# First-layer FFN of a fused two-layer transformer: weight high parts by casting DMAs, some relus on VectorE and roundings on ScalarE, all gating on ScalarE

## The chip, the cores and the metric

One Trainium2 chip, eight cores. Each core runs the same program on two of sixteen batch elements of 256 tokens; nothing is exchanged between cores. The metric is the device time in microseconds of the slowest core.

## What is computed

```
x = x + 0.5 * ffn0(layernorm(x));  x = x + attn0(layernorm(x));  x = x + 0.5 * ffn0(layernorm(x))
x = x + 0.5 * ffn1(layernorm(x));  x = x + attn1(layernorm(x));  x = x + 0.5 * ffn1(layernorm(x))

def ffn0(x):                       # 8 experts of width 512, top 2, one shared expert; x: (T, 128)
    probs = softmax(x @ router_w.T)
    topk_p, topk_i = top_k(probs, 2);  combine[t, topk_i] = topk_p / sum(topk_p)
    mlp = lambda x, fc, proj: square(relu(x @ fc.T)) @ proj.T
    return sum(mlp(x, w_fc[e], w_proj[e]) * combine[:, e] for e in range(8)) + mlp(x, shared_fc, shared_proj)
```

attn0 and attn1 are sliding-window attentions with 16 heads, ffn1 a mixture of 64 experts with silu. The change is about ffn0, which is called twice with the same weights, and about how all weights get their high parts.

## The kernel before

The five engines are programmed by hand, each with its own queue that runs in order; they meet through semaphores. Every product of fp32 matrices is made of three fp32r matmuls (`three`, L1280 to L1282): each operand is held as a rounded high part (`hi`) and the rest (`lo = value - hi`), and hi x hi, hi x lo and lo x hi are added. So each weight and each activation needs one rounding and one subtraction before TensorE can use it.

`PHASES` is F0, A0, F0, F1, A1, F1, and each phase has two items, one for each batch element. An F0 item is 18 units (`NU0`): two units of the shared expert, then four pairs of experts with four units each. In unit c

- PE multiplies up (`up`, 6 matmuls of 256 columns) into one of three PSUM banks (`UPB = 3`; unit c waits until the relu of unit c-3 has read its bank), turns the gated tokens of a later pair (`turn_xe`, units 0, 3, 6, 10), and multiplies down for unit c-5 (`LAG = 5`, 6 matmuls);
- ACT does the relu (r_f from the bank, L741), the square (h_f, L749), and for pairs of experts the rounding of the turned tokens (xehi, L731);
- POOL rounds h_f to hhi (L614), and DVE subtracts to hlo (L1107). DVE also makes xelo (L1100).

The gates are applied before the experts, not after: relu and square are homogeneous, so a token's square-rooted gate is multiplied into its normalized x (`gated_x`). For a pair q of experts that is four instructions of 128x128; POOL makes the two of the first expert (L601) and ACT the two of the second (L719). They are queued after the square of units 0, 1, 3 and 7 (`GATED_X`); pair 0 of the second item is queued in unit 15 of the first. DVE computes the gates in units 11 to 14 of the item before (`GATE_DVE`, 17 steps); the last, `gate`, is L1037. `TAKES` says which engine does what in which unit; r_f and h_f have four buffers each, hhi and hlo six.

The weights come in as 29 pieces of up to 128x768 in four stage buffers (SP's DMAs, L531; a stage buffer is loaded again once the piece's lo is made). For each piece ACT (`BY_ACT`, 11 pieces, L791) or POOL (18 pieces, L580) rounds to hi, and DVE subtracts to lo two units later (L939). Pieces 0 to 11 are the FFN's own weights and are split in its first item, 12 to 15 are A0's in the second item, 16 to 26 are F1's in the third and fourth item, and 27 and 28 are A1's in F1. F1 does not start until the last of its pieces has its lo.

In the second item of a phase, and in the item after it, DVE has other work between its subtractions: in unit 5 it adds the finished product to x (`x_add`, L979, after PE has turned it back) and computes the statistics of the next item (L950 to L959), in unit 7 the normalized xn (L964).

Of the kernel before, what the change touches and what calls it, by code (L numbers as in the profile page):

```python
# [256 lines left out]
def build(nc, x_in, w0_in, router_in, wqkv_in, wout_in, w1_in, bias1_in, const_in, sel_in,  # L257
          wa1_in, bqk1_in, wo1_in, brow1_in, out):
    with ExitStack() as ctx:
# [151 lines left out]
        w_lo = sem("w_lo")  # L411
        probs_zeroed = sem("probs_zeroed")
# [21 lines left out]
        act_made = Made("act", {"act": sem("act_by_act")})  # L434
# [4 lines left out]
        xe_ready = Signal(sem("xe_ready"), F0=PAIRS)  # L439
# [52 lines left out]
        pieces, piece_at = [], {}  # L492

        def add_pieces(dram, hi, lo, cols, when):
            first = len(pieces)
            for n, c in enumerate(range(0, cols, PIECE)):
                size = min(PIECE, cols - c)
                piece_at.setdefault(when(n), []).append(len(pieces))
                pieces.append((dram[:, c:c + size], hi[:, c:c + size], lo[:, c:c + size], size))
# [7 lines left out]
        PA0 = add_pieces(wqkv_in, wqkv_hi[:], wqkv_lo[:], 3 * HEADS * DH0, lambda n: (0, 1, 3 + 3 * n))  # L507
        P1 = add_pieces(w1_in, flat(w1hi), flat(w1lo), NC1 * 256, lambda n: (2, (3 + 3 * n) // NU0, (3 + 3 * n) % NU0))
        PA1 = add_pieces(wa1_in, wa1_hi[:], wa1_lo[:], 1024 + P, lambda n: (3, 0, 8 + 4 * n))


        BY_ACT = [0, 2, 5, 8, 11] + [i for i in range(*P1) if (i - P1[0]) % 2 == 0]

        def hi_split(i):

            if i in BY_ACT:
                return w_hi_by_act, BY_ACT.index(i) + 1
            return w_hi, i + 1 - sum(k < i for k in BY_ACT)

# [42 lines left out]
        def _(pool):  # L562
# [4 lines left out]
            def pieces_hi(ph, it, step):  # L567

                for i in piece_at.get((ph, it, step), ()):
                    if i in BY_ACT:  # L570
                        continue
                    _, hi, _, n = pieces[i]
                    pool.wait_ge(dma_stage[i % STAGES], 16 * (i // STAGES + 1))
# [6 lines left out]
                    nc.gpsimd.tensor_scalar(hi, stage[:, i % STAGES, 0:n], 1.0, 1.0, ALU.mult, ALU.mult).then_inc(w_hi, 1)  # L580
# [11 lines left out]

            def gated_x(ph, it, q):

                if q == 0:
                    pool.wait_ge(gate_dve.sem, gate_dve.at(ph, it, gate_dve.per["F0"]))

                if xe_turned.past(ph, it, q - 1):
                    pool.wait_ge(xe_turned.sem, xe_turned.at(ph, it, q - 1))
# [83 lines left out]
        def _(act):  # L683
# [28 lines left out]
            def gated_x(ph, it, q):  # L712
# [1066 lines left out]
```

## Time and profile before

| | us |
|---|---|
| median of 3 runs (418.89 to 419.5) | 419.25 |
| the profiled execution | 419.76 |
| its span, slowest core (the eight: 413.4 to 418.0) | 418.0 |
| busy PE, DVE, ACT, POOL | 364.0, 298.2, 294.8, 210.3 |

The profiled execution's time is that of the whole program; the span runs from the first to the last instruction of the slowest core, core 1, to which all rows below belong. A busy PE is not a PE at its peak, since its matmuls are pipelined. Successive instructions of one engine overlap a little in the records (an instruction of 0.69 us can be followed 0.60 us after its start), so the distance between two starts is the better measure of what an instruction costs its engine.

### The profile page before, as it was taken

The page shows a single profiled execution, that of the slowest core. Times are in us where ns is not written, and L with a number is a line of the kernel's source. Part 1 is how long each engine was busy: PE and PEld are TensorE (multiplying, and loading weights), DVE is VectorE, ACT ScalarE, POOL GpSimd, SP SyncE. Part 2 cuts the span into 40 slices and gives each one's busy share as a digit, 9 for nine tenths or more (in the row PEclk, how much of TensorE's full clock was granted, in tenths as well). Part 3 has the DMA queues.
Part 4 walks back from the last instruction along what each step waited for, and adds up shares of the span by engine and source line. Part 5 has one row for each costly group of instructions (what it writes and reads, how often), then busy time and mean ns, then how long its engine had stood idle before and what let it go on. Part 6 is the DMA issues. An engine that isn't in the chain of part 4 may idle for free.

```text
span 418.0 us, 8626 instructions; the slowest of 8 cores (413.4 to 418.0 us)
## 1 busy us (share of the span) xinstructions
PE 364.0 (87%) x2868; PEld 320.9 (77%) x2868; DVE 298.2 (71%) x882; ACT 294.8 (71%) x708; POOL 210.3 (50%) x314
## 2 busy tenths in 40 slices
PE   2399889999999889887996998999799989798996
PEld 2298789986777569877996897989567657797995
DVE  4689879836566647986795878855768855868753
ACT  2588689767875549876894676666879965586772
POOL 2679578624444428875661255055558650134153
PEclk9999999999999999996998998999979999999999
DMA  7627402200000001212200100000000000000000
GB/s 170 182 78 196 127 0 77 78 0 2 2 2 2 2 1 41 66 49 75 72 26 0 28 2 0 2 0 2 2 2 2 0 2 2 0 2 0 14 2 13
DMA packets 7998, 13.80 MB, mean 33 GB/s; under 512 B 1329, under 2 KB 4274, under 8 KB 7954
## 3 DMA queue, kind: packets, MB, share of 16 engines
q1 hardware_dynamic: 7954, 13.26, 11.4%
q8 instruction: 23, 0.38, 0.4%
q14 instruction: 21, 0.17, 0.1%
HBM read 12.99 MB, written 0.26 MB: 32 GB/s over the span
## 4 chain that ended last, share of the span: by engine, by line
PE 50%; DVE 22%; issue 11%; POOL 9%; ACT 5%; DMA 2%; SPq 1%; DVEq 0%; POOLq 0%; ACTq 0%
PE bank L1280 11%; PE bank L1281 10%; PE bank L1282 10%; DVE hlo L1107 5%; PE bank L1616 4%; POOL hhi L614 4%; DVE h_f L1155 3%; PE bank L1639 3%; PE bank L1487 2%; PE bank L1605 2%; POOL xe L601 2%; PE bank L1582 2%; DMA stage<-in_w 2%; DVE xn L964 2%; PE bank L1607 2%
## 5 line engine op out<-in xcount | busy, mean ns | idle before, releaser
L741 ACT ACTIVATE r_f<-bank 128x512 f32<-128x512 f32 (+1 forms) x140 | 81.9, 585 | 19.9 <-PE bank L1282 18.8
L1107 DVE TENSOR_TENSOR hlo<-h_f,hhi 128x512 fp32r<-128x512 f32 (+1 forms) x108 | 84.5, 796 | 14.1 <-POOL hhi L614 12.1
L614 POOL TENSOR_SCALAR hhi<-h_f 128x512 fp32r<-128x512 f32 x72 | 60.6, 845 | 28.7 <-ACT h_f L749 27.6
L668 POOL TENSOR_SCALAR probs<-probs,rsums 128x128 f32<-128x128 f32 (+1 forms) x128 | 51.1, 412 | 44.0 <-DVE rsums L1198 43.8
L1155 DVE TENSOR_TENSOR h_f<-bank,r_f 128x512 f32<-128x512 f32 x64 | 43.9, 689 | 37.3 <-PE bank L1487 34.3
L617 POOL TENSOR_TENSOR hlo<-h_f,hhi 128x512 fp32r<-128x512 f32 x32 | 42.1, 1318 | 50.5 <-ACT hhi L757 50.5
L847 ACT ACTIVATE probs<-masked,negmax 128x128 f32<-128x128 f32 (+1 forms) x128 | 53.5, 421 | 19.1 <-DVE negmax L1184 18.6
L757 ACT ACTIVATE hhi<-h_f 128x512 fp32r<-128x512 f32 (+1 forms) x68 | 42.0, 618 | 34.8 <-DVE h_f L1155 33.9
L1184 DVE CUSTOM_DVE_ANT_0 masked<-bank,consts 128x128 f32<-128x128 f32 (+1 forms) x128 | 36.0, 319 | 34.8 <-PE bank L1607 34.3
L1280 PE MATMUL bank<-xehi,w0hi 128*128 128x256 f32 x128 | 39.4, 308 | 10.3 <-DVE xelo L1100 8.1
L749 ACT ACTIVATE h_f<-r_f 128x512 f32<-128x512 f32 x72 | 45.4, 632 | 2.3 <-DVE hlo L1107 0.6
L1280 PE MATMUL bank<-hhi,w0hi 128*128 128x256 f32 x144 | 42.9, 298 | 0.8 <-ACT acc_sb L695 0.8
L1280 PE MATMUL bank<-xthi,w1hi 128*128 128x256 f32 x132 | 39.6, 300 | 4.1 <-DVE w1lo L939 4.1
L1280 PE MATMUL bank<-hhi,w1hi 128*128 128x256 f32 x132 | 42.1, 319 | 0.8 <-ACT acc_sb L695 0.8
L1281 PE MATMUL bank<-hlo,w0hi 128*128 128x256 f32 x144 | 41.0, 285 | 0.0
L1282 PE MATMUL bank<-hhi,w0lo 128*128 128x256 f32 x144 | 41.0, 285 | 0.0
L1281 PE MATMUL bank<-xtlo,w1hi 128*128 128x256 f32 x132 | 38.2, 289 | 0.0
L1282 PE MATMUL bank<-xthi,w1lo 128*128 128x256 f32 x132 | 37.9, 287 | 0.0
L585 POOL TENSOR_TENSOR rstd<-var,nhalf 128x2 f32<-128x2 f32 x12 | 10.5, 877 | 53.2 <-DVE var L959 53.2
L1282 PE MATMUL bank<-xehi,w0lo 128*128 128x256 f32 x128 | 37.2, 291 | 0.0
L1281 PE MATMUL bank<-xelo,w0hi 128*128 128x256 f32 x128 | 37.2, 291 | 0.0
L1281 PE MATMUL bank<-hlo,w1hi 128*128 128x256 f32 x132 | 36.8, 279 | 0.0
(164 smaller groups left out, 1065.7 us busy)
## 6 DMA issues: line engine op xcount, KB each, us to landing
stage<-in_w SPq DMA_DIRECT2D x23, 384.0 KB, 3.3
stage<-in_wqkv SPq DMA_DIRECT2D x4, 384.0 KB, 4.3
wout<-in_wout SPq DMA_DIRECT2D x1, 512.0 KB, 6.4
sel<-in_sel SPq DMA_DIRECT2D x1, 384.0 KB, 7.6
stage<-in_wa SPq DMA_DIRECT2D x1, 384.0 KB, 3.1
x<-in_x SPq DMA_DIRECT2D x2, 128.0 KB, 5.1
wo<-in_wo SPq DMA_DIRECT2D x1, 256.0 KB
out<-x SPq DMA_DIRECT2D x2, 128.0 KB, 2.3
```

The source lines that it names most:

```text
L614: nc.gpsimd.tensor_scalar(hi, h, 1.0, 1.0, ALU.mult, ALU.mult).then_inc(hi_made.by(g), 1)
L617: nc.gpsimd.tensor_tensor(lo, h, hi.bitcast(F32), ALU.subtract).then_inc(lo_made.by(g), 1)
L668: ins = nc.gpsimd.tensor_scalar(p, p, rsums[:, u % PR, t:t + 1], 1.0, ALU.mult, ALU.mult)
L741: nc.scalar.activation(r_f[:, g % RR, 0:n], bank[g % UPB][:, 0:n], func).then_inc(act_made.by(g), 1)
L749: nc.scalar.activation(h_f[:, g % HR, :], r_f[:, g % RR, :], ACT.Square).then_inc(h_made.by(g), 1)
L757: nc.scalar.activation(hhi[:, g % RING, 0:n], h_f[:, g % HR, 0:n], ACT.Copy).then_inc(hi_made.by(g), 1)
L847: ins = nc.scalar.activation(dst, src, ACT.Exp, bias=negmax[:, u % PR, t:t + 1], scale=-1.0, accum_out=sums[:, u % PR, t:t + 1])
L1107: nc.vector.tensor_tensor(hlo[:, g % RING, 0:n], h_f[:, g % HR, 0:n], hhi[:, g % RING, 0:n].bitcast(F32), ALU.subtract).then_inc(lo_made.b ...
L1155: ins = nc.vector.tensor_tensor(h, bank[gate_bank(ph, it, c)][:], r, ALU.mult)
L1280: nc.tensor.matmul(o, whi, vhi, start=start, stop=False)
L1281: nc.tensor.matmul(o, whi, vlo, start=False, stop=False)
L1282: return nc.tensor.matmul(o, wlo, vhi, start=False, stop=stop)
```

## The change

Four parts.

1. Pieces 4 to 28 get their high part by a DMA that casts fp32 to fp32r on the way from HBM (L596 in the new numbering). POOL issues it; pieces 1 and 3 stay on POOL and 0 and 2 on ACT. SP still loads every piece into its stage buffer for DVE's subtraction, which now waits for both. The issue stands two units earlier than the rounding did in the first item (not before unit 0), one unit earlier for F1's pieces and in the same unit for the others; DVE's subtractions stay in the same units, except A0's and A1's, which come one unit later.
2. In units 5, 10 and 15 of each F0 item DVE does the relu (L1159, ahead of the subtraction of the unit before), and ACT the rounding to hhi (after the relu of the next unit).
3. ACT does all four gating instructions of a pair; `xe_ready` is gone.
4. For these three units ACT has no relu and POOL no rounding.

```diff
+RELU_BY_DVE = (5, 10, 15)
 def takes(kind, c):
     if kind == "F1":
         return dict(act="act", h="dve", hi="act", lo="pool" if c in POOL_LO else "dve")
+    if c in RELU_BY_DVE:
+        return dict(act="dve", h="act", hi="act", lo="dve")
     return dict(act="act", h="act", hi="pool", lo="dve")
...
-        P0 = add_pieces(w0_in, flat(w0hi), flat(w0lo), NC0 * 256, lambda n: (0, 0, -1 if n < STAGES else CPP * n // 2 - 5))
-        P1 = add_pieces(w1_in, flat(w1hi), flat(w1lo), NC1 * 256, lambda n: (2, (3 + 3 * n) // NU0, (3 + 3 * n) % NU0))
-        BY_ACT = [0, 2, 5, 8, 11] + [i for i in range(*P1) if (i - P1[0]) % 2 == 0]
+        P0 = add_pieces(w0_in, flat(w0hi), flat(w0lo), NC0 * 256, lambda n: (0, 0, -1 if n < STAGES else max(0, CPP * n // 2 - 7)),
+                        lambda n: -99 if n < STAGES else min(4, CPP * n // 2 - 3))
+        P1 = add_pieces(w1_in, flat(w1hi), flat(w1lo), NC1 * 256, lambda n: (2, (2 + 3 * n) // NU0, (2 + 3 * n) % NU0), lambda n: 3)
+        BY_ACT = [0, 2]
+        BY_DMA = list(range(STAGES, len(pieces)))
...
+                    if i in BY_DMA:
+                        if i - len(dma_hi) in BY_DMA:
+                            pool.wait_ge(w_lo, i - len(dma_hi) + 1)
+                        nc.gpsimd.dma_start(hi, dram).then_inc(hi_split(i)[0], 16)
...
-                for j in range(BT):
-                    ins = nc.scalar.activation(xe[:, q % 2, 1, j, :], xn[:, it, j, :], ACT.Identity,
-                                               scale=gate[:, it, j, 2 * q + 1:2 * q + 2])
+                for e in range(2):
+                    for j in range(BT):
+                        ins = nc.scalar.activation(xe[:, q % 2, e, j, :], xn[:, it, j, :], ACT.Identity,
+                                                   scale=gate[:, it, j, 2 * q + e:2 * q + e + 1])
                 ins.then_inc(xe_by_act.sem, 1)
...
-                    if ph == 0 or it or c >= len(A_ACTS):
+                    if c not in RELU_BY_DVE and (ph == 0 or it or c >= len(A_ACTS)):
                         act_of(ph, it, c, ACT.Relu)
...
                         xe_hi_of(ph, it, TURN_XE[c])
+                    if c - 1 in RELU_BY_DVE:
+                        hi_of(ph, it, c - 1)
                     square_of(ph, it, c)
...
                         xe_lo_of(ph, it, TURN_XE[c - 1])
+                    if c in RELU_BY_DVE:
+                        relu_of(ph, it, c)
                     if c >= 1:
                         lo_of(ph, it, c - 1)
...
+            def relu_of(ph, it, c):
+                g = slot(ph, it, c)
+                dve.wait_ge(up_done.sem, up_done.at(ph, it, c + 1))
+                dve.wait_ge(*h_made.at(g - RR))
+                nc.vector.tensor_scalar(r_f[:, g % RR, :], bank[g % UPB][:], 0.0, None, ALU.max).then_inc(act_made.by(g), 1)
...
             def turn_xe(ph, it, q):
-                pe.wait_ge(xe_ready.sem, xe_ready.at(ph, it, q + 1))
                 pe.wait_ge(xe_by_act.sem, xe_by_act.at(ph, it, q + 1))
```

ACT's queue from unit 14 of the first item to the rounding of the second item's first pair, before. The two xe gate that pair; the relu r_f ahead of it is unit 15's.

```order
L741 ACTIVATE r_f<-bank 128x512
L749 ACTIVATE h_f<-r_f 128x512
L741 ACTIVATE r_f<-bank 128x512
L749 ACTIVATE h_f<-r_f 128x512
L719 ACTIVATE xe<-xn,gate 128x128 x2
L741 ACTIVATE r_f<-bank 128x512
L749 ACTIVATE h_f<-r_f 128x512
L741 ACTIVATE r_f<-bank 128x512
L749 ACTIVATE h_f<-r_f 128x512
L741 ACTIVATE r_f<-bank 128x512
L731 ACTIVATE xehi<-bank 128x512
```

The same in the changed kernel:

```order
L745 ACTIVATE r_f<-bank 128x512
L753 ACTIVATE h_f<-r_f 128x512 x2
L723 ACTIVATE xe<-xn,gate 128x128 x4
L745 ACTIVATE r_f<-bank 128x512
L761 ACTIVATE hhi<-h_f 128x512
L753 ACTIVATE h_f<-r_f 128x512
L745 ACTIVATE r_f<-bank 128x512
L753 ACTIVATE h_f<-r_f 128x512
L745 ACTIVATE r_f<-bank 128x512
L735 ACTIVATE xehi<-bank 128x512
```

Unit 15's relu is gone, its square is the second of the `x2` and stands ahead of the gating; the gating has four instructions, and the rounding of unit 15 stands after the relu of unit 16.

DVE's queue at the same place, in the changed kernel, from the last steps of the gates on:

```order
L1041 TENSOR_TENSOR g_m<-g_m,g_sq 128x16
L1043 TENSOR_TENSOR g_m<-g_m,g_sq 128x16
L1045 TENSOR_TENSOR gate<-g_m 128x16
L1115 TENSOR_TENSOR hlo<-h_f,hhi 128x512
L1159 TENSOR_SCALAR r_f<-bank 128x512
L1115 TENSOR_TENSOR hlo<-h_f,hhi 128x512 x4
L1108 TENSOR_TENSOR xelo<-bank,xehi 128x512
```

L1159 is the relu of unit 15; before, five hlo stood between gate and xelo and no relu.

DVE's queue in units 4 to 6 of the second item, before and then in the changed kernel:

```order
L1100 TENSOR_TENSOR xelo<-bank,xehi 128x512
L1107 TENSOR_TENSOR hlo<-h_f,hhi 128x512
L939 TENSOR_TENSOR wqkv_lo<-stage,wqkv_hi 128x768
L979 SCALAR_TENSOR_TENSOR x<-bank,x 128x256
L950 BN_STATS stats<-x 128x6 x2
L955 BN_AGGR mv<-stats 128x2 x2
L959 TENSOR_SCALAR var<-mv 128x2
L1107 TENSOR_TENSOR hlo<-h_f,hhi 128x512 x2
```

```order
L1108 TENSOR_TENSOR xelo<-bank,xehi 128x512
L1115 TENSOR_TENSOR hlo<-h_f,hhi 128x512
L987 SCALAR_TENSOR_TENSOR x<-bank,x 128x256
L958 BN_STATS stats<-x 128x6 x2
L963 BN_AGGR mv<-stats 128x2 x2
L967 TENSOR_SCALAR var<-mv 128x2
L1159 TENSOR_SCALAR r_f<-bank 128x512
L1115 TENSOR_TENSOR hlo<-h_f,hhi 128x512
L947 TENSOR_TENSOR wqkv_lo<-stage,wqkv_hi 128x768
L1115 TENSOR_TENSOR hlo<-h_f,hhi 128x512
```

The relu of unit 5 stands behind the addition to x and the statistics, and wqkv_lo comes one unit later.

## Rows read from the trace of the kernel before

**Rows 1.** The four F0 items: us; engines' busy (instructions), clock, DMA share, GB/s.

```profile
20.40:49.50 29.10, 26.58 (x192) 25.35 (x193) 26.66 (x55) 21.49 (x42) 21.45 (x24) 1.00 0.52 145
49.50:86.90 37.40, 35.30 (x293) 34.58 (x292) 28.21 (x40) 30.47 (x58) 26.14 (x34) 1.00 0.15 44
156.90:190.80 33.90, 27.63 (x220) 26.09 (x220) 28.92 (x59) 28.01 (x56) 28.51 (x35) 0.98 0.19 59
190.80:223.20 32.40, 27.94 (x212) 27.56 (x212) 26.77 (x54) 26.58 (x47) 18.67 (x24) 0.91 0.15 44
```

**Rows 2.** PE's waits over the whole span: us in total, times, longest us.

```profile
PE bank L1280 <- DVE xelo L1100: 8.1, 6, 3.1
PE bank L1327 <- POOL xe L601: 6.7, 3, 4.7
PE bank L1280 <- DVE w1lo L939: 4.1, 1, 4.1
```

**Rows 3.** DVE's groups, 49.5 to 80 us: busy us, mean ns | idle before.

```profile
L1107 DVE TENSOR_TENSOR hlo<-h_f,hhi 128x512 fp32r<-128x512 f32 x21 | 18.6, 918 | 4.0 <-POOL hhi L614 4.0
```

**Rows 4.** DVE's timeline in the second item: start us, us.

```profile
57.77 1.30 DVE L1107 TENSOR_TENSOR hlo<-h_f,hhi 128x512 fp32r<-128x512 f32 x1 [0.64 <-POOL hhi L614]
60.28 0.69 DVE L1107 TENSOR_TENSOR hlo<-h_f,hhi 128x512 fp32r<-128x512 f32 x1 [0.61 <-POOL hhi L614]
```

**Rows 5.** ACT's groups, 49.5 to 80 us; and its weight copies, 156.9 to 190.8.

```profile
L741 ACT ACTIVATE r_f<-bank 128x512 f32<-128x512 f32 x20 | 11.9, 594 | 2.9 <-PE bank L1282 2.0
...
L791 ACT ACTIVATE w1hi<-stage 128x768 fp32r<-128x768 f32 x3 | 2.5, 828 | 0.0
```

**Rows 6.** POOL's groups, 49.5 to 80 us.

```profile
L614 POOL TENSOR_SCALAR hhi<-h_f 128x512 fp32r<-128x512 f32 x20 | 16.5, 824 | 5.1 <-ACT h_f L749 4.2 <-PE bank L1282 0.7
L601 POOL TENSOR_SCALAR xe<-xn,gate 128x128 f32<-128x128 f32 x8 | 4.7, 598 | 1.4 <-DVE gate L1037 1.4
L580 POOL TENSOR_SCALAR wqkv_hi<-stage 128x768 fp32r<-128x768 f32 x4 | 3.7, 937 | 0.0
```

**Rows 7.** ACT's timeline at the step from the first to the second item.

```profile
49.09 0.70 ACT L719 ACTIVATE xe<-xn,gate 128x128 f32<-128x128 f32 x2 [2.70 <-DVE gate L1037]
49.70 0.58 ACT L741 ACTIVATE r_f<-bank 128x512 f32<-128x512 f32 x1
...
50.84 0.58 ACT L741 ACTIVATE r_f<-bank 128x512 f32<-128x512 f32 x1
...
52.47 0.59 ACT L731 ACTIVATE xehi<-bank 128x512 fp32r<-128x512 f32 x1
```

**Rows 8.** DVE's timeline at the same step.

```profile
48.88 0.17 DVE L1037 TENSOR_TENSOR gate<-g_m 128x16 f32<-128x16 f32 x1
...
54.02 0.68 DVE L1100 TENSOR_TENSOR xelo<-bank,xehi 128x512 fp32r<-128x512 f32 x1
```

**Rows 9.** DVE's timeline in unit 5 of the second item.

```profile
62.18 0.41 DVE L979 SCALAR_TENSOR_TENSOR x<-bank,x 128x256 f32<-128x256 f32 x1
...
63.43 0.17 DVE L959 TENSOR_SCALAR var<-mv 128x2 f32<-128x2 f32 x1
```

**Rows 10.** ACT's timeline in the second item: unit 5's square, two later relus.

```profile
61.32 0.63 ACT L749 ACTIVATE h_f<-r_f 128x512 f32<-128x512 f32 x1
...
75.27 0.60 ACT L741 ACTIVATE r_f<-bank 128x512 f32<-128x512 f32 x1
...
76.69 0.60 ACT L741 ACTIVATE r_f<-bank 128x512 f32<-128x512 f32 x1
```

**Rows 11.** DVE's timeline at the end of the fourth item.

```profile
220.59 1.70 DVE L1107 TENSOR_TENSOR hlo<-h_f,hhi 128x512 fp32r<-128x512 f32 x2
222.21 0.94 DVE L939 TENSOR_TENSOR w1lo<-stage,w1hi 128x768 fp32r<-128x768 f32 x1
```

**Rows 12.** POOL's timeline: the first pair's gating.

```profile
15.56 2.14 POOL L601 TENSOR_SCALAR xe<-xn,gate 128x128 f32<-128x128 f32 x2 [0.73 <-DVE gate L1037]
```

**Rows 13.** DMA issues of SP over the span: count, KB each, median us to landing.

```profile
stage<-in_w SPq DMA_DIRECT2D x23, 384.0 KB, 3.3
stage<-in_wqkv SPq DMA_DIRECT2D x4, 384.0 KB, 4.3
```

More of the change, by code:

```diff
@@ L411, in build @@
         w_lo = sem("w_lo")
+        dma_hi = [sem(f"dma_hi{i}") for i in range(4)]
         probs_zeroed = sem("probs_zeroed")
@@ L489, in width, with add_pieces @@
             return N * len(chunks_of(PHASES[ph], c))
-        pieces, piece_at = [], {}
-        def add_pieces(dram, hi, lo, cols, when):
+        pieces, piece_at, lo_at = [], {}, {}
+        def add_pieces(dram, hi, lo, cols, when, later):
             first = len(pieces)
@@ L497, in add_pieces @@
                 size = min(PIECE, cols - c)
-                piece_at.setdefault(when(n), []).append(len(pieces))
+                ph, it, step = when(n)
+                piece_at.setdefault((ph, it, step), []).append(len(pieces))
+                it, step = divmod(UNITS[PHASES[ph]] * it + step + later(n), UNITS[PHASES[ph]])
+                lo_at.setdefault((ph, it, step), []).append(len(pieces))
                 pieces.append((dram[:, c:c + size], hi[:, c:c + size], lo[:, c:c + size], size))
@@ L517, in hi_split @@
                 return w_hi_by_act, BY_ACT.index(i) + 1
+            if i in BY_DMA:
+                n = BY_DMA.index(i)
+                return dma_hi[n % len(dma_hi)], 16 * (n // len(dma_hi) + 1)
             return w_hi, i + 1 - sum(k < i for k in BY_ACT)
@@ L571, in pieces_hi @@
                         continue
-                    _, hi, _, n = pieces[i]
-                    pool.wait_ge(dma_stage[i % STAGES], 16 * (i // STAGES + 1))
+                    dram, hi, _, n = pieces[i]
+                    if i not in BY_DMA:
+                        pool.wait_ge(dma_stage[i % STAGES], 16 * (i // STAGES + 1))
                     if i in range(*P1):
@@ L591, in sqrt_of @@
                                         phalf[:], ALU.pow).then_inc(gate_sqrt.sem, 1)
[L593 to L599, printed above, removed]
-                for j in range(BT):
-                    ins = nc.gpsimd.tensor_scalar(xe[:, q % 2, 0, j, :], xn[:, it, j, :],
-                                                  gate[:, it, j, 2 * q:2 * q + 1], 1.0, ALU.mult, ALU.mult)
-                ins.then_inc(xe_ready.sem, 1)
             def parts_of_unit(ph, it, c):
@@ L622, in ffn_item @@
                     pieces_hi(ph, it, c)
-                    if PHASES[ph] == "F0":
-                        for item, q in gated_at(it, c):
-                            gated_x(ph, item, q)
                     if c == 6 and (ph, it) == (3, 0):
@@ L931, in pieces_lo @@
             def pieces_lo(ph, it, step):
-                for i in piece_at.get((ph, it, step - 2 if step >= 2 else -2), ()):
+                for i in lo_at.get((ph, it, step), ()):
                     piece_lo(i)
@@ L938, in piece_lo @@
                 dve.wait_ge(*hi_split(i))
+                if i in BY_DMA:
+                    dve.wait_ge(dma_stage[i % STAGES], 16 * (i // STAGES + 1))
                 nc.vector.tensor_tensor(lo, stage[:, i % STAGES, 0:n], hi.bitcast(F32), ALU.subtract).then_inc(w_lo, 1)
```

12 lines of the change are left out of this document (6 added, 6 removed).

## Prediction

> **What bounds the kernel now.** I read the views in this order: busy time by stretch, TensorE's waits, the groups of one stretch by engine, and the timelines of ACT and DVE at three places. The first layer's FFN runs twice, as four items in the stretches of [rows 1]: together 132.8 us of the 418.0 us span. The reader should see that no engine idles in them: of each stretch PE is busy 82 to 94%, DVE 75 to 92%, ACT 74 to 83% and POOL 58 to 84%, so none can take work for nothing. Only the second item (49.5 to 86.9) is close to TensorE's own pace: its units follow each other every 1.41 us, which the relus at 75.27 and 76.69 show [rows 10]. The other items lose time to DVE: PE waits 8.1 us for xelo and 4.1 us for the last w1lo, and 6.7 us for POOL's xe [rows 2].
>
> DVE is late partly because of POOL. An hlo subtraction that reads two tiles in SBUF takes 0.69 us when POOL is idle and 1.30 us when both are at it [rows 4]; the next instruction starts about 0.08 us before the end of the last, so I count 0.60 us for one alone. The mean is 0.918 us for 21 of them in 30.5 us [rows 3]. That is 21 x 0.30 = 6.3 us lost in one stretch, or some 0.3 us a unit.
>
> **The change, part by part.**
>
> *Gating by ACT.* A pair's gating is four ACT instructions where ACT did two and POOL two. Two of them take 0.70 us, with 0.61 to the start of the next instruction [rows 7], 0.30 each, so each of the 16 pairs costs ACT 0.6 us more: 2.4 us an item. POOL loses 16 x 2 x 0.6 = 19 us of work, reading by [rows 6]. At the start of the program POOL's two take 2.14 us [rows 12], ACT's four would take 0.70 + 0.61 = 1.31: -0.8 us on the path, since PE waits for them there.
>
> *Relu and rounding in units 5, 10, 15.* ACT gives a relu (0.594 us, [rows 5]) and takes a copy of the same size: 0. POOL loses 12 roundings of 0.824 us [rows 6], 9.9 us. DVE gains 12 relus; no row shows that one, so it lies between the 0.60 us of a subtraction alone and the 0.918 us mean. I take 0.6, as a bank and no second SBUF tile is read, like xelo with 0.68 [rows 8]. That is 7.2 us on DVE, 1.8 us an item.
>
> *Casting DMAs.* Nine ACT copies of 128x768 go (three in the first item, six in the third and fourth; 0.828 us each [rows 5], 0.75 to the next instruction, so 2.2 and 4.5 us), and 16 on POOL at 0.937 us [rows 6], 15 us. POOL issues 25 DMAs instead. What an issue costs POOL no row shows: as a lower bound 0.1 us, as an upper one 1.5 us; I take 1.0, near the copy it replaces, so POOL is 10 us worse off by this part, which the 29 us of the two parts above cover. From the ninth piece on an issue also waits for the w lo of four pieces before, which DVE has in its queue two units ahead of POOL's place, and POOL's hhi stand behind it; DVE is about one unit behind POOL, so I count 0, and its lag is what would make it more. Their landing is unknown too: a plain load of the same 384 KB lands 3.3 us after its issue, or 4.3 [rows 13]. A piece is read by DVE four units after POOL's issue in the first item and three in the others, 4.2 to 5.6 us at 1.41 us a unit, plus DVE's lag, so I count 0, with an upper end of 1 us a piece for the eight pieces of the first item, where the DMA share is already 0.52 and its traffic grows from 145 to about 250 GB/s. By the Trainium skill (DMA: Bandwidth & Descriptors, "Anatomy of one DMA") one such transfer would take 2 us plus its bytes at 436 GB/s, an estimate of 2.9 us; the 0 above would stay by that too.
>
> Over the four items ACT takes on 9.8 us and gives up 6.7; DVE takes on 7.2 and gets back what POOL no longer holds up; POOL is relieved by 19 + 10 - 10 = 19 us. In totals that is a fair exchange. **What decides is the order**, at three places.
>
> *Place 1, the step from first to second item (and third to fourth).* The gates are ready at about 49.05 us. Before, ACT gates (49.09), does two relus and two squares, one more relu, and starts xehi at 52.47: 3.4 us [rows 7]. Now DVE's relu of unit 15 stands behind the gate and one hlo in DVE's queue, and ACT's square of unit 15, which waits for it, stands ahead of the gating. So: hlo 0.60, relu 0.60, square 0.63, four gatings 1.2, then relu, hhi, square, relu, square, relu at about 0.56 each, 3.4: 6.4 us. That is +3.0 us for xehi. Before, DVE then let xelo wait until 54.02 although xehi was made at 53.06 [rows 7, 8], so 0.9 of it was hidden: +2.1. From this the earlier gates go off: -0.8 of the start and about -1.3 of DVE's faster subtractions in the first item (half of 14 units x 0.3, less two relus, is 0.9; with fewer waits for POOL 1.3). First to second: about 0. Third to fourth: DVE was later still there, so nearly all of it is hidden, but ACT's late exponential of the gates adds: +1.
>
> *Place 2, unit 5 of the second and fourth items.* DVE's relu stands behind the addition to x at 62.18, which waits for PE, and the statistics that end at 63.60 [rows 9]. Relu ends at 64.1; ACT squared this unit at 61.32 [rows 10]. ACT is held 2.8 us. It then has 0.27 us a unit to spare (1.41 less the 1.14 between the relus at 49.70 and 50.84, [rows 7]) but four more gating instructions in unit 7 (0.6) and the copy in unit 6 (0.54). Its lag reaches 3.4 to 3.9 us at unit 8. PE may run ahead of a relu by three banks, 4.23 us from one up to the next on the same bank; the relu normally ends 1.5 us after that start, so 2.7 us of lag are free. Over: about 1.0 us, and again at units 10 and 15, where relu waits in DVE's queue: +1.0. The second item goes from 37.4 to about 39.4: +2. The fourth has waits of its own that take up half: +1.
>
> *Place 3, the end of the fourth item.* PE waits for the last w1lo, which DVE starts at 222.21 behind two hlo from 220.59 [rows 11]. Now relu 15 (0.6) comes ahead of these and the second hlo waits for ACT's square, relu and hhi, 0.63 + 0.58 + 0.55 = 1.8 us after that relu: 0.6 + 1.8 - 0.7 (the other hlo meanwhile) = +1.7; POOL's relief in this tail (hlo pair 1.70 us for 1.20) gives 0.7 back: +1.0.
>
> Sum: 0 + 1 + 2 + 1 + 1 = +5, less 1 us for DVE's relief in the fourth item that I have not otherwise counted: **+4 us** on the profiled execution's 419.76 us, 423.8. That execution is 0.5 us above the median of 419.25, so 423.3 against the median; I say 423. Unsure by about 4 us, as each place rests on how late DVE is.
>
> **Rivals.**
>
> *A: DVE's relief decides (faster).* POOL works 94.8 of the 132.8 us of [rows 1], and 19 + 10 + 15 = 44 us of that, all reading SBUF, go. If the 0.3 us a unit that DVE loses shrink in proportion, DVE gets back 44/95 of 72 x 0.3, 10 us, for 7.2 us of relus; it reaches units 5, 10 and 15 before ACT wants them, and a third of the 18.9 us of waits in [rows 2] goes: -6.3, 413. For it: [rows 4]. Against it: places 1 and 2 are order, not load. It decides from the point at which relu 5 ends within 2.7 us of its normal time. The clock would add to it: in 190.8 to 223.2 it was granted at 0.91, and the missing 0.09 of 32.4 us means 5.8 us at the lower of the two levels (1.2 for 2.4 GHz), behind the longest wait for xelo, worth 2.9 us if that wait goes. By the Trainium skill (SBUF — State Buffer, "Who interferes with whom") a VectorE instruction with two SBUF inputs is held up by a GpSimd instruction that reads SBUF, not by one that only writes it. By that rule the 25 issues hold DVE up nowhere, which gives this rival; were they to hold it up like the copies, DVE would get back 4 us for its 7 and the sum would be +7. Chance 0.32.
>
> *B: the casting DMAs come late (slower still).* Two transfers share each piece and POOL sends the second behind its own queue; DVE waits in order for it, then everything does. At 1 us a piece in the first item on top of the forecast: +8 to +10, 429. Against it: the share of 0.52 leaves room. By the Trainium skill (the same page, "SBUF: two separate sides") GpSimd cannot write descriptors while VectorE is in a two-port mode, which would make some issues longer; no row here shows it. Chance 0.12.
>
> *C: no difference.* The waits go into each other's slack. 419. Chance 0.10.
>
> **How the numbers follow.** The forecast has 0.46. Within 0.2% (0.8 us, about what a measurement can tell here) is C: 0.10. Slower is the forecast and B: 0.58. Faster is A: 0.32. The forecast's own range, by the unsure 4 us, is 419 to 427. To leave out no more than 2 in 10 it has to reach past A's centre and to B's: 412 to 429 us.
>
> **What would show it.** In the profile after: DVE's relu 5 of the second item ends 3 us or more after PE's product, and ACT's square behind it waits for DVE; an interval from gate to xehi of 6 us rather than 3.4; hlo means of 0.75 us for 0.92; PE waiting for ACT's or DVE's r_f in the second item, where it waits for none now; the casting DMAs' landing under 5 us. The forecast is wrong if DVE's relus come early, if PE's waits for xelo and w1lo shrink, or if DVE waits for DMAs.

## The result and the profile after

The changed kernel takes 428.9 us (median of 4 runs, 428.79 to 429.03) against 419.38 for the kernel before: ratio 1.0221, interval 1.0203 to 1.0239. It is slower by 9.5 us; the forecast was slower by 4. 428.9 lies beyond the forecast's own 419 to 427, and just inside the wider 412 to 429.

Where the 9.5 us lie is read from the same stretches as [rows 1]: from the first matmul of an item's xehi, or of the next item's xthi, to the next such start. Busy time by stretch, core 1 after:

```profile
19.67:50.99 31.32, 25.55 (x192) 24.32 (x193) 25.85 (x59) 19.15 (x41) 13.30 (x18) 0.95 0.90 231
50.99:93.35 42.36, 36.18 (x291) 34.62 (x292) 26.23 (x42) 32.40 (x69) 14.31 (x22) 1.00 0.27 76
163.43:198.26 34.83, 29.24 (x220) 27.63 (x220) 27.51 (x61) 26.86 (x60) 16.17 (x24) 0.95 0.42 118
198.26:232.24 33.98, 26.16 (x213) 25.13 (x213) 27.11 (x57) 25.14 (x53) 12.75 (x20) 0.98 0.38 108
```

Against [rows 1] the four items are longer by 2.2, 5.0, 0.9 and 1.6 us; the start (to 19.67) is 0.7 shorter, the rest of the program 1.0 shorter. Together that is 8.0, core 1's step from 418.0 to 426.0; the slowest core went from 418.0 to 427.2, and the medians of the two groups of four cores (dies) from 415.7 and 415.1 to:

```profile
die 0 (median of its cores): 425.6 us, clock 0.968
die 1 (median of its cores): 424.4 us, clock 0.972
```

Two things in these lines are as wanted: POOL's busy time in the four stretches went from 94.8 to 56.5 us, and DVE's fell although it has twelve relus more. Over the four stretches together no engine is busier than before. What grew is idle time. TensorE's clock explains little of it: on core 1 the granted clock went from 0.971 of 418.0 us to 0.968 of 426.0, so 12.1 and 13.6 us were missing (the share that was not granted times the span); the 1.5 us between them are the most that it can have cost. The waits of ACT name the rest. This view lists for core 1, from 19 to 240 us, the line that waited, what it waited for, us in total, times, the longest:

```profile
ACT h_f L753 <- DVE r_f L1159: 33.9, 12, 6.6
```

ACT's square stood 33.9 us, 2.8 us on average, for DVE's twelve relus. TensorE's waits in the same stretch, core 1 after:

```profile
PE bank L1297 <- DVE xelo L1108: 7.2, 7, 2.0
PE bank L1297 <- DVE w1lo L947: 5.7, 1, 5.7
PE bank L1297 <- DVE w0lo L947: 3.4, 2, 2.1
PE bank L1297 <- DVE r_f L1159: 3.2, 3, 2.2
PE bank L1297 <- ACT acc_sb L698: 2.6, 2, 1.5
PE bank L1343 <- ACT xe L723: 1.6, 2, 0.8
```

Before, in 20 to 240 us, xelo stood at 8.1, w1lo at 4.1, w0lo at 1.3, acc_sb at 1.1, and POOL's xe at:

```profile
PE bank L1327 <- POOL xe L601: 2.0, 2, 1.6
```

(The 6.7 of [rows 2] hold one more wait of 4.7 at the start of the program.) So the wait for POOL's xe has become one for ACT's, w1lo, w0lo and acc_sb (the finished product of the item before, which ACT copies out) have grown by 1.6, 2.1 and 1.5, and the wait for DVE's r_f is new.

The step from the first to the second item, ACT's timeline after (start us, us):

```profile
43.69 0.63 ACT L753 ACTIVATE h_f<-r_f 128x512 f32<-128x512 f32 x1
50.88 0.63 ACT L753 ACTIVATE h_f<-r_f 128x512 f32<-128x512 f32 x1 [6.56 <-DVE r_f L1159]
51.42 1.26 ACT L723 ACTIVATE xe<-xn,gate 128x128 f32<-128x128 f32 x4
...
55.73 0.59 ACT L735 ACTIVATE xehi<-bank 128x512 fp32r<-128x512 f32 x1
```

and DVE's:

```profile
43.10 0.96 DVE L947 TENSOR_TENSOR w0lo<-stage,w0hi 128x768 fp32r<-128x768 f32 x1 [2.13 <-DMA w0hi<-in_w]
...
49.47 0.17 DVE L1045 TENSOR_TENSOR gate<-g_m 128x16 f32<-128x16 f32 x1
49.56 0.68 DVE L1115 TENSOR_TENSOR hlo<-h_f,hhi 128x512 fp32r<-128x512 f32 x1
50.16 0.68 DVE L1159 TENSOR_SCALAR r_f<-bank 128x512 f32<-128x512 f32 x1
...
53.71 0.69 DVE L1115 TENSOR_TENSOR hlo<-h_f,hhi 128x512 fp32r<-128x512 f32 x1 [2.27 <-ACT hhi L761]
```

The reader should see the loop: DVE waits 2.13 us for a transfer, then computes the gates, and only then comes to relu 15, at 50.16; ACT has done nothing since 44.3 (its square of unit 15 needs relu 15); and DVE in turn waits 2.27 us for the rounding that ACT could not do. The end of the second item goes the same way. DVE's timeline there, then ACT's:

```profile
83.67 1.09 DVE L947 TENSOR_TENSOR wqkv_lo<-stage,wqkv_hi 128x768 fp32r<-128x768 f32 x1 [0.19 <-DMA wqkv_hi<-in_wqkv]
84.68 0.68 DVE L1159 TENSOR_SCALAR r_f<-bank 128x512 f32<-128x512 f32 x1
```

```profile
85.39 0.63 ACT L753 ACTIVATE h_f<-r_f 128x512 f32<-128x512 f32 x1 [2.61 <-DVE r_f L1159]
...
88.60 1.07 ACT L866 ACTIVATE qk<-bank 128x512 f32<-128x512 f32 x2
```

After this stop ACT has three squares, two relus and a rounding to do before the qk of the attention, for which PE waits (1.3 us, the row of its waits in 19 to 100 us):

```profile
PE bank L1297 <- ACT qk L866: 1.3, 1, 1.3
```

### The profile page after: what moved, and what is told of

It reads as the page before. It is cut to its first block, busy times and chain, and to the rows that moved or that the text cites. A ratio compares the mean times of both kernels' runs of the same rounds, so it can differ in the third digit from the quotient of the medians.

```text
span 427.2 us, 8644 instructions; the slowest of 8 cores (423.2 to 427.2 us)
## 1 busy us (share of the span) xinstructions
PE 366.0 (86%) x2868; PEld 321.3 (75%) x2868; DVE 295.2 (69%) x894; ACT 294.4 (69%) x731; POOL 170.2 (40%) x279
## 4 chain that ended last, share of the span: by engine, by line
PE 43%; DVE 23%; issue 15%; ACT 10%; POOL 4%; DMA 3%; SPq 1%; ACTq 0%; DVEq 0%; POOLq 0%
PE bank L1297 9%; PE bank L1298 8%; PE bank L1299 8%; PE bank L1632 4%; DVE hlo L1115 4%; DVE h_f L1172 3%; PE bank L1655 3%; PE bank L1503 2%; PE bank L1621 2%; PE bank L1598 2%; DVE masked L1201 2%; DVE r_f L1159 2%; DMA stage<-in_w 2%; ACT r_f L745 2%; PE bank L1623 2%
## 5 line engine op out<-in xcount | busy, mean ns | idle before, releaser
L1115 DVE TENSOR_TENSOR hlo<-h_f,hhi 128x512 fp32r<-128x512 f32 (+1 forms) x108 | 76.6, 715 | 24.2 <-ACT hhi L761 14.0
L745 ACT ACTIVATE r_f<-bank 128x512 f32<-128x512 f32 (+1 forms) x128 | 74.5, 582 | 10.3 <-PE bank L1299 10.1
L620 POOL TENSOR_SCALAR hhi<-h_f 128x512 fp32r<-128x512 f32 x60 | 41.5, 693 | 86.3 <-ACT h_f L753 85.7
L761 ACT ACTIVATE hhi<-h_f 128x512 fp32r<-128x512 f32 (+1 forms) x80 | 49.5, 619 | 33.5 <-DVE h_f L1172 32.6
L753 ACT ACTIVATE h_f<-r_f 128x512 f32<-128x512 f32 x72 | 45.3, 630 | 35.2 <-DVE r_f L1159 33.9
L1201 DVE CUSTOM_DVE_ANT_0 masked<-bank,consts 128x128 f32<-128x128 f32 (+1 forms) x128 | 36.0, 319 | 32.5 <-PE bank L1623 32.0
L1297 PEld LDWEIGHTS bank<-xehi,w0hi 128*128 128x128 f32 x128 | 25.9, 203 | 16.8 <-DVE xelo L1108 9.5
L1298 PE MATMUL bank<-xtlo,w1hi 128*128 128x256 f32 x132 | 37.7, 285 | 0.0
```

Of the source, the lines that this page charges most:

```text
L620: nc.gpsimd.tensor_scalar(hi, h, 1.0, 1.0, ALU.mult, ALU.mult).then_inc(hi_made.by(g), 1)
L745: nc.scalar.activation(r_f[:, g % RR, 0:n], bank[g % UPB][:, 0:n], func).then_inc(act_made.by(g), 1)
L753: nc.scalar.activation(h_f[:, g % HR, :], r_f[:, g % RR, :], ACT.Square).then_inc(h_made.by(g), 1)
L761: nc.scalar.activation(hhi[:, g % RING, 0:n], h_f[:, g % HR, 0:n], ACT.Copy).then_inc(hi_made.by(g), 1)
L1115: nc.vector.tensor_tensor(hlo[:, g % RING, 0:n], h_f[:, g % HR, 0:n], hhi[:, g % RING, 0:n].bitcast(F32), ALU.subtract).then_inc(lo_made.b ...
L1201: ins = nc.vector.tensor_tensor_reduce(out=MASKEDS[a.kind][:, u % MASKED_BUFS, cols], in0=bank[u % 2][:, cols], in1=mask[:, cols], scale=- ...
```

## The experiments

For the experiments the change falls into three parts: the casting DMAs, the gating by ScalarE, and the relus on VectorE with their rounding on ScalarE. The first seven runs take them apart and put them together. Times are medians; the ratio to the kernel before, with its interval, is the better number, as not all runs were on one chip. Where a part is given in us by ratio, it is the difference of two ratios times 419 us.

**undo_relu.** The changed kernel with the relus and roundings as before.

```diff
-    if c in RELU_BY_DVE:
-        return dict(act="dve", h="act", hi="act", lo="dve")
```

> The changed kernel without relu on VectorE and rounding on ScalarE in units 5, 10, 15 (gating by ScalarE and casting DMAs stay). Theory O (a relu behind other work in VectorE's queue stops ScalarE, which sat idle 33.9 us for 12 of them on core 1): 8 to 10 us come back, 419 to 421 us, ScalarE's idle time for r_f of VectorE is gone, the first-to-second step from gate to xehi is near 4 us again. Theory D (the casting DMAs come late): at most 2 us come back, 427. Theory G (ScalarE's four more gating instructions): at most 2 us, 427.

Measured 416.22 us, ratio 0.9928 (0.9903 to 0.9953). More came back than theory O asked: 12.7 us (12.3 by ratio), to below the kernel before. The relus on VectorE, with their roundings on ScalarE, are more than the whole loss; the other two parts together win 3 us.

**undo_dma.** High parts by copies, on the schedule of before.

```diff
-        BY_ACT = [0, 2]
-        BY_DMA = list(range(STAGES, len(pieces)))
+        BY_ACT = [0, 2, 5, 8, 11] + [i for i in range(*P1) if (i - P1[0]) % 2 == 0]
```

> The changed kernel with the weights' high parts copied by ScalarE and GpSimd from the staged tile as before, on the schedule of before. Theory O: the 2.2 us that TensorE waits for w0lo at 44.1 and the 0.4 us for wqkv_lo at 84.8 go, but ScalarE has nine copies more: 426 to 428 us. Theory D: most of the 9.5 us go, 421.

Measured 434.84, ratio 1.0369 (1.0334 to 1.0404). Both theories missed: without the casting DMAs the kernel is 5.9 us slower still. They are no loss here but help. That a held-up ScalarE has no room for nine copies more would explain it; no run tries that by itself.

**undo_gating.** GpSimd gates half again.

```diff
+                for j in range(BT):
+                    ins = nc.gpsimd.tensor_scalar(xe[:, q % 2, 0, j, :], xn[:, it, j, :],
+                                                  gate[:, it, j, 2 * q:2 * q + 1], 1.0, ALU.mult, ALU.mult)
+                ins.then_inc(xe_ready.sem, 1)
```

> The changed kernel with the gating shared between GpSimd and ScalarE as before. Theory O: the start loses its 0.7 us and TensorE waits for xe of GpSimd again, while ScalarE has 9.6 us less to do in all: 427 to 430 us. Theory G: the held-up ScalarE is what costs, and 5 us or more come back, 424 or less.

Measured 429.88, ratio 1.0236 (1.0187 to 1.0285, three runs), not to be told from the changed kernel's 1.0221. ScalarE's load from gating is not the cause; theory G falls.

**only_relu.** The kernel before with the relus and roundings alone.

```diff
+RELU_BY_DVE = (5, 10, 15)
```

> The kernel before with only the relus of units 5, 10, 15 on VectorE and their roundings on ScalarE. Theory O: nearly the whole loss is there, 426 to 429 us. Theory D: 421 at most. If the loss needs the other parts (ScalarE loaded with all gating), 422 to 424.

Measured 431.28, ratio 1.0284 (1.0248 to 1.0320), somewhat more than expected: the loss needs no other part.

**only_dma.** The casting DMAs and their schedule alone.

```diff
+                        nc.gpsimd.dma_start(hi, dram).then_inc(hi_split(i)[0], 16)
```

> The kernel before with only the casting DMAs and their schedule. With all gating by ScalarE and with VectorE's relus they were worth 5.9 us (434.8 less 428.9). Theory O, in which ScalarE's nine copies less are what helps and ScalarE is not held up here: 3 to 5 us faster than before, 414 to 416. If the gain needs the other two parts: 418 to 420. Theory D: slower than before.

Measured 418.77, ratio 0.9995 (0.9978 to 1.0012): no difference. The 3 to 5 us of theory O are not there, the slower kernel of theory D isn't either; 418 to 420 was put down for a gain that needs the other parts. **only_gating** is the same test for the gating:

```diff
-                    if PHASES[ph] == "F0":
-                        for item, q in gated_at(it, c):
-                            gated_x(ph, item, q)
```

> The kernel before with only all gating by ScalarE. With the relus on VectorE it cost 3.5 us while ScalarE and GpSimd copied the weights (434.8 less 431.3), and won 1.0 us with the casting DMAs (428.9 less 429.9). If the sign hangs on ScalarE's copies: 419 to 422 here. If it hangs on the relus alone: faster than before, 417 to 418.5, by the 0.8 us of the start and the wait for GpSimd's xe that goes.

Measured 419.1, ratio 0.9997 (0.9983 to 1.0010). Neither part alone changes the time, both together win 0.7%. Whether the gain of the two together repeats is the question of **undo_relu_again**:

> The kernel of the first experiment again (casting DMAs and gating by ScalarE, no relu on VectorE), against the kernel before on the same chip as the other two: 0.993 of it, 416.2 us, if the two parts that are worth nothing alone are worth 3 us together; 0.998 to 1.000 if that was the chip of that day.

Measured 417.36 with a ratio of 0.9936 (0.9916 to 0.9957): it repeats. That neither part changes the total alone does not mean that it does nothing. The third item of core 1, before [rows 1] 33.90 us, in only_dma, only_gating and undo_relu:

```profile
157.36:189.95 32.59, 27.08 (x221) 25.86 (x221) 28.24 (x58) 26.00 (x53) 25.22 (x38) 0.99 0.45 128
157.65:190.17 32.52, 27.18 (x220) 25.96 (x220) 27.30 (x58) 29.42 (x63) 19.35 (x25) 1.00 0.21 62
158.45:188.90 30.45, 26.71 (x220) 26.00 (x220) 25.42 (x58) 26.81 (x59) 19.28 (x27) 1.00 0.50 135
```

Each part wins 1.3 to 1.4 us there, and pays for it elsewhere. The same stretches as medians over the eight cores, in us (the second item here ends with ACT's first v of the attention, which takes 70.3 us in every kernel):

| | start | first item, to the second's first xe | second item from there | third item | fourth item | rest |
|---|---|---|---|---|---|---|
| before | 20.2 | 34.3 | 31.9 | 33.9 | 31.5 | 193.5 |
| only_dma | 20.4 | 36.1 | 31.9 | 32.5 | 31.7 | 193.0 |
| only_gating | 20.2 | 34.4 | 32.7 | 32.6 | 32.3 | 193.8 |
| undo_relu (both) | 19.8 | 35.0 | 32.7 | 31.0 | 30.7 | 191.6 |
| undo_relu_again | 20.0 | 35.4 | 32.8 | 30.3 | 30.7 | 191.4 |
| after | 19.6 | 37.7 | 36.5 | 34.9 | 34.0 | 192.4 |

The casting DMAs cost 1.7 us in the first item, where VectorE waits 0.3 to 3.4 us for one of them, by core, and the gating costs 0.9 in the second, where TensorE waits for the acc_sb that ScalarE makes later (lines in the next section). In the third item the two gains add up. What only the two together have is part of the first item's cost back, 0.8 us in the fourth item and about 2 us in the rest of the program. Why is not shown; TensorE's clock may have a share in it, as 2.0 us of it are missing in the third and fourth item before and none in undo_relu (the share not granted times the stretch, medians over the cores).

Now the relus: is it their place in the queue, VectorE's added work, or the rounding?

**relu_early.** The same work, VectorE's relu one step earlier.

```diff
                 for c in range(NU0):
+                    if c + 1 in RELU_BY_DVE:
+                        relu_of(ph, it, c + 1)
                     pieces_lo(ph, it, c)
                     prepare(ph, it, c)
...
-                    if c in RELU_BY_DVE:
-                        relu_of(ph, it, c)
```

> The changed kernel, but VectorE's relu of units 5, 10, 15 stands one step earlier in VectorE's queue, ahead of the weight pieces, the addition to x, the statistics and the gates of that step. The work on each engine is the same. Theory O (the relu's place in VectorE's queue decides): ScalarE's idle time for r_f of VectorE falls from 33.9 us to under 15, and half or more of the 12.7 us between this kernel and the one without these relus comes back: 423 or less. Theory L (VectorE's added 8.2 us of work decide): within 2 us of 428.9. Theory R (the rounding on ScalarE decides): also about 428.

Measured 418.97, ratio 0.9975 (0.9953 to 0.9997): 10 of the 12.3 us are back without taking an instruction from any engine. ScalarE's waits, core 1, same stretch:

```profile
ACT h_f L753 <- DVE r_f L1159: 10.5, 6, 5.8
```

33.9 became 10.5. Most of what is left is one wait of 5.8 us at the step from first to second item, where the relu still stands behind the late w0lo and most of the steps of the gates.

**load_only.** No relu on VectorE, but twelve instructions of the same length that nobody waits for.

```diff
+                if PHASES[ph] == "F0" and c in (4, 9, 14):
+                    k = 3 * (it + 2 * (ph > 0)) + c // 5
+                    nc.vector.tensor_reduce(spare[:, k:k + 1], h_f[:, g % HR, 0:n], AX_X, ALU.add)
```

> The kernel without the relus on VectorE (the one at 416.2 us), with one more VectorE instruction ahead of hlo at the place of each: a sum over the 128x512 tile h_f, whose result nobody uses and nobody waits for, 12 of them, about 0.6 us each. Theory L: most of the 12.7 us come with it, 425 or more. Theory O: VectorE's time alone costs little, 416 to 420.

Each sum stands ahead of an hlo, which it delays, but no other engine waits for the sum. Measured 419.14, ratio 0.9995 (0.9978 to 1.0013), 0.7% over undo_relu's 0.9928. The group of its sums on DVE, core 1 (busy us, mean ns):

```profile
L1113 DVE TENSOR_REDUCE spare<-h_f 128x1 f32<-128x512 f32 x12 | 8.1, 678 | 0.6 <-POOL hhi L618 0.6
```

8.1 us of VectorE cost 2.8 us of time. So load is a real part, but about a quarter of the loss.

**round_pool.** Relus on VectorE in place, the rounding by GpSimd.

```diff
-        return dict(act="dve", h="act", hi="act", lo="dve")
+        return dict(act="dve", h="act", hi="pool", lo="dve")
```

> The changed kernel with the relus still on VectorE, but the roundings of units 5, 10, 15 on GpSimd as before: ScalarE has 12 x 0.53 = 6.4 us less. Theory O: the wait for the relu is untouched; GpSimd's rounding starts as soon as the square is done instead of behind the next relu, so 0.5 to 1 us a place at most comes back: 424 to 428. Theory R: 6 us or more come back, 422 or less.

Measured 424.72, ratio 1.0130 (1.0097 to 1.0162): some 4 us back, at the near end of what O allows; R's 6 us are not reached. **early_pool** joins it with the earlier place:

> The relus of units 5, 10, 15 on VectorE one step earlier, and their rounding on GpSimd. The earlier place alone brought 428.9 to 418.2, the rounding alone to 424.7. If the two add up: 414. If the rounding only mattered because it stood in a held-up ScalarE: 417 to 419, the same as the earlier place alone.

Measured 419.69, ratio 0.9997 (0.9983 to 1.0011). They don't add up. With the relu in time, the rounding on ScalarE costs nothing that these runs can tell; it was dear only behind a stop.

**late_square.** VectorE's queue as in the changed kernel, but ScalarE does its next relu, and what else stands at that step, ahead of the square that waits.

```diff
                     if c - 1 in RELU_BY_DVE:
+                        square_of(ph, it, c - 1)
                         hi_of(ph, it, c - 1)
-                    square_of(ph, it, c)
+                    if c not in RELU_BY_DVE:
+                        square_of(ph, it, c)
```

> The changed kernel with ScalarE's square and rounding of units 5, 10, 15 behind its relu of the next unit; VectorE's queue is as in the changed kernel. Theory H (what costs is that ScalarE, in order, stops all its other work at the square): ScalarE gets a relu of 0.55 us and what stands at that step out of its way each time, 12 places, and more where several things follow: 3 us or more come back, 426 or less. Theory T (what costs is that the unit's own chain, relu, square, rounding, hlo, ends late): the chain is as late or 0.5 us later, 429 to 431.

Measured 423.36, ratio 1.0075 (1.0054 to 1.0096): 5 to 6 us back, although VectorE's queue and with it the place of the relu are unchanged. ScalarE's waits, core 1:

```profile
ACT xe L723 <- DVE gate L1047: 11.0, 2, 7.2
ACT h_f L753 <- DVE r_f L1161: 10.5, 10, 3.4
```

The wait for r_f fell from 33.9 to 10.5; a part of it turned into a wait for the gates, which come from VectorE too. This is what theory H expected: about half of the loss is paid for an engine that works in order and stands still before one late operand.

**relu_15** and **relu_5_10** split the three units.

```diff
-RELU_BY_DVE = (5, 10, 15)
+RELU_BY_DVE = (15,)
```

> The changed kernel with only unit 15's relu on VectorE and its rounding on ScalarE, of each of the four items. Without any of them the kernel takes 416.2 us, with all three 428.9: 12.7 us. Theory E (ends: at unit 15 the next item's or stage's first matmuls wait at once for what ScalarE and VectorE have left to do): 7 us or more of the 12.7, 423 to 425. Theory U (unit 5, behind the addition to x, as the prediction's second place had it): at most 4 us, 419 to 420.

> The changed kernel with units 5 and 10 only. Theory E: at most 5 of the 12.7 us, 418 to 421. Theory U: 8 us or more, 424 to 427. If the three places are additive, its excess over 416.2 and that of unit 15 alone add up to 12.7 us.

Measured 422.08 with 1.0060 (1.0037 to 1.0082), and 422.29 with 1.0072 (1.0050 to 1.0094). Over 0.9928 that is 1.3% and 1.4%, 5.5 and 6.0 us, with a sum of 11.6 for 12.3 by the same ratios. Neither E nor U: it is nearly additive, and the four relus at unit 15 cost about as much as the eight at units 5 and 10, so about twice as much each.

**early_pool_5_10** looked for a better kernel: units 5 and 10, early, rounding on GpSimd.

> The changed kernel with VectorE's relus of units 5 and 10 only, one step earlier in its queue, and their rounding on GpSimd as before: ScalarE has eight instructions less than in the kernel of 416.2 us, VectorE eight more and never late. Theory O: 414 to 416.5, below both kernels. Theory L: VectorE's eight instructions cost some 2 us, as the twelve sums cost 3: 418.

Measured 418.97, ratio 1.0002 (0.9975 to 1.0029). Not below, so theory O missed. ScalarE's waits for r_f are down to two of 2.0 us together on core 1; the time fits theory L, in which VectorE's load is what is left, as in load_only. The best version stays the one without the relus, 0.993 of the kernel before.

## Why the prediction came out as it did

**The direction and the cause held.** The forecast rested on order, a relu behind other work in VectorE's queue with ScalarE waiting at its square, and relu_early, load_only and late_square bear it out. Some single numbers were near too. Gate to xehi at the first step: 49.64 (the gate's end) to 55.73, 6.1 us, for the 6.4 forecast. Relu 5 of the second item, DVE's timeline after, starts behind the addition to x and the statistics:

```profile
65.71 0.42 DVE L987 SCALAR_TENSOR_TENSOR x<-bank,x 128x256 f32<-128x256 f32 x1 [2.48 <-PE bank L1360]
...
67.06 0.69 DVE L1159 TENSOR_SCALAR r_f<-bank 128x512 f32<-128x512 f32 x1
```

and ACT stood 3.42 us there for a forecast of 2.8. The mean of hlo in the same part of the second item (50.99 to 81.5 us) is 732 ns, for the 750 forecast, against 918 in [rows 3]:

```profile
L1115 DVE TENSOR_TENSOR hlo<-h_f,hhi 128x512 fp32r<-128x512 f32 x16 | 11.6, 732 | 7.0 <-ACT hhi L761 3.5 <-POOL hhi L620 3.3
```

Two of the prediction's own signs of being wrong did appear: DVE waited for a casting DMA (2.13 us), and PE's waits for xelo shrank, from 8.1 to 7.2.

**The step that failed is the price of the late relus.** The forecast's prices for the order are 2.1 + 1 + 2 + 1 + 1.7 = 7.8 us, and its gains 0.8 + 1.3 + 0.7 + 1 = 3.8. The runs give 12.3 us for the relus with their roundings (1.0221 against 0.9928) and a gain of 3.0 for the other two parts together. The price was too small by 4.5. The gain was near as a sum, but not for the forecast's reasons: by the table above the other two parts lose 0.7 us in the first item, where most of it was forecast, and win 2.8 in the third. By the same table (after less undo_relu) the relus cost 2.7, 3.8, 3.8 and 3.3 us in the four stretches, where the forecast had 2.1, 2, 1 and 2.7, so it is the third item and the second that were mis-sized.

**The terms, one by one.** On core 1 the change is +8.0, and the terms can be set against it. For the step from first to second item, stretches that end at the second item's first xe matmul, as the prediction reckoned it; before, then after:

```profile
20.37:54.76 34.39, 30.29 (x221) 28.66 (x221) 30.82 (x61) 26.68 (x52) 25.79 (x31) 1.00 0.44 124
54.76:86.90 32.14, 31.62 (x263) 31.31 (x264) 24.08 (x34) 25.31 (x48) 21.80 (x28) 1.00 0.17 50
```

```profile
19.67:57.48 37.81, 29.29 (x220) 27.66 (x220) 28.98 (x63) 25.58 (x55) 15.16 (x21) 0.96 0.75 191
57.48:93.35 35.87, 32.44 (x263) 31.29 (x264) 23.10 (x37) 25.98 (x55) 12.46 (x20) 1.00 0.31 89
```

- *Start to the second item's first xe: forecast 0, measured +2.7* (3.4 longer, started 0.7 earlier). The forecast was -0.8 for the start, -1.3 for faster subtractions and +2.1 for the order at the step. TensorE's groups of matmuls in the two traces give -1.65 at 40.4 us, then +2.2, then +2.15 at the step. The two gains (2.1 forecast) and the order's price were near. What was not is the +2.2 between, the wait for one casting DMA (DVE's row at 43.10 above), counted at 0: rival B's mechanism, at one piece instead of eight. It is there without the relus too: in undo_relu the same two groups of matmuls lie 2.0 us further apart than before. The casting DMAs as a whole do not make the change slower, though: alone they give 0.9995 (only_dma), and without them the changed kernel is slower still (undo_dma).
- *Second item from there: forecast +2, measured +3.7.* **The forecast's 1.0 at unit 5 failed in its mechanism.** 0.85 us are lost there, but TensorE loses them ahead of relu 5, waiting for acc_sb, and it does so in only_gating too, with all relus on ScalarE. Its waits in 55 to 70 us, before, after and in only_gating:

```profile
PE bank L1280 <- ACT acc_sb L695: 0.5, 1, 0.5
PE bank L1297 <- ACT acc_sb L698: 1.5, 1, 1.5
PE bank L1265 <- ACT acc_sb L679: 1.4, 1, 1.4
```

  So that near number is luck: the 3.42 us for which ACT stood at relu 5 did not reach TensorE there; its next wait over 0.15 us is 0.26 us at 77.19. Unit 10 and what surrounds it cost 0.8. **The other miss is the end of the item**, 2.1 us, for which the forecast had no more than unit 15's share of its 1.0 for units 10 and 15. Relu 15 stands behind two hlo and a low part of wqkv (which waits 0.19 us for its DMA), ACT loses 2.61 us and then has three squares to do before its qk copies. The prediction gave ScalarE's lag a free allowance (2.7 us until PE feels it) everywhere; at the end of a stage there are no later units to absorb it.
- *Third item and the step to the fourth: forecast +1, measured +0.9.* A near number by luck, as the next point shows.
- *Fourth item and its end: forecast +1 and +1 less 1, measured +1.6.* PE waits for the last w1lo 5.7 us instead of 4.1: +1.6, the term forecast at +1.0. DVE's timeline shows the order as foreseen, hlo held by ACT's rounding, then w1lo, now 1.38 us long:

```profile
230.20 0.69 DVE L1115 TENSOR_TENSOR hlo<-h_f,hhi 128x512 fp32r<-128x512 f32 x1 [1.10 <-ACT hhi L761]
230.81 1.38 DVE L947 TENSOR_TENSOR w1lo<-stage,w1hi 128x768 fp32r<-128x768 f32 x1
```

  The small net terms of the third and fourth item hide larger ones that cancel. Against undo_relu (30.45 us above, and 31.61 for the fourth) the relus cost 4.4 and 2.4 us on core 1, while the other two parts had won 3.5 and 0.8. The forecast's 1 us for DVE's relief was too small by three, and its price for the relus in the third item by as much.
- *Why the casting DMA was late.* The tile w0hi over the program (core 1, min, median, max):

```profile
DMA to landing us min/median/max: 3.7/5.8/10.5
```

  The piece issued at 32.62 landed at 43.1. Forecast was under 5 us, from the 3.3 and 4.3 of [rows 13], since "the share of 0.52 leaves room". The share became 0.90 (the first stretch after), and SP's loads of the stage took 4.8 us for 3.3. The page of after, its slowest core:

```profile
stage<-in_w SPq DMA_DIRECT2D x23, 384.0 KB, 4.8
w1hi<-in_w POOLq DMA_DIRECT2D x11, 384.0 KB, 3.7
w0hi<-in_w POOLq DMA_DIRECT2D x8, 384.0 KB, 6.1
```

  By the Trainium skill (DMA: Bandwidth & Descriptors, "Anatomy of one DMA") a transfer takes 2 us plus its bytes at 436 GB/s, for this one an estimate of 2.9 us; the fastest w0hi here took 3.7, and the median of 5.8 is twice the estimate, with two queues busy.
- *The issues on POOL,* taken at 1.0 us between bounds of 0.1 and 1.5 for which no row stood, took 0.54 to 0.77, less than the 1.0 of the sum, so POOL was relieved by more than forecast.
- *One reading was off:* POOL is not idle beside the hlo of 0.69 us in [rows 4]. It starts an hhi while that hlo runs, which takes 0.84 us where others take 0.61 or 0.62, so there it seems to be POOL that was held up. POOL's timeline before:

```profile
60.62 0.84 POOL L614 TENSOR_SCALAR hhi<-h_f 128x512 fp32r<-128x512 f32 x1 [0.36 <-ACT h_f L749]
```

**The rivals.** A had a premise that holds, faster subtractions of DVE (732 ns for 918), and the wrong fate for it: a gain exists, 0.7% with the relus left out (how much of it is DVE's relief is not shown), but the relus were not early enough for it to count. Its condition was that relu 5 end within 2.7 us of its normal time; in relu_early, where ScalarE's stops at unit 5 are gone or 0.3 us long (core 1), the kernel is indeed a little faster than before, by 0.25% and not by 1.5%. The wait for xelo behind which A saw the low clock shrank from 3.06 to 0.93 us, and the granted clock of the fourth item did rise from 0.91 to 0.98; the item still got 1.6 us longer. B's cause is there at one piece, but alone it makes nothing slower (only_dma, 0.9995). C fell.

## What to carry over

Moving an instruction from engine X to engine Y in the middle of a chain X, Y, X cost little here by its duration (2.8 us) and much by its place (10 us): Y reaches it when its queue does, and X, in order, stops with everything it has behind it. Look for what stands ahead of it in Y's queue, above all a wait; issue it a step early, or let X do its next independent work before the operand is wanted. Price such a stop anew at each end of a stage, where there are no later units to take up the lag. And read a part that changes nothing in the total by stretches: it may win in one what it loses in another, and a second part may give back the loss.

## What the runs showed that was not expected

- *A DMA issue on POOL does not slow VectorE's two-input subtraction.* POOL's timeline and then DVE's, core 1 after: two issues from 27.40 to 28.53, with an hlo beside the second of them at its undisturbed 0.68 us; below, hhi on POOL and an hlo beside it at 1.10.

```profile
27.40 1.13 POOL L596 DMA_DIRECT2D w0hi<-in_w  x2
...
80.58 0.73 POOL L620 TENSOR_SCALAR hhi<-h_f 128x512 fp32r<-128x512 f32 x1
```

```profile
27.92 0.68 DVE L1115 TENSOR_TENSOR hlo<-h_f,hhi 128x512 fp32r<-128x512 f32 x1
...
80.76 1.10 DVE L1115 TENSOR_TENSOR hlo<-h_f,hhi 128x512 fp32r<-128x512 f32 x1
```

  Over the eight cores, the 22 hlo that overlap an issue by a third or more, and no other instruction of POOL, had a median of 692 ns against 682 for those that overlap nothing of POOL. By the Trainium skill (SBUF — State Buffer, "Who interferes with whom") it is a GpSimd instruction that reads SBUF which holds up a VectorE instruction with two SBUF inputs; the 0.68 and the 1.10 us agree with that, if an issue reads no SBUF, which no row here shows.
- *Work that no other engine waits for has a price.* 8.1 us of sums on a VectorE that is busy 75 to 92% of these stretches before [rows 1] cost 2.8 us, a third of their duration.
- *A casting DMA of 384 KB can take 10.5 us* from issue to landing while SP's loads fill the first item, against 3.7 at best (core 1); in undo_relu the longest took 12.1.
